# Flamingo block on one core: maxima of the second unit issued before other DMA work, flag steps moved between layer-norm steps

**Profiler page.** The page is one execution under the profiler, slowest core; times in us unless marked ns, Lnnn a source line. Parts: engine busy times, 40 slices in busy tenths (PEclk is TensorE's granted clock), DMA queues, the critical chain, the costliest instruction groups (busy, mean ns, idle before and its releaser), DMA issues.

```text
span 671.7 us, 17025 instructions
## 1 busy us (share of the span) xinstructions
PE 626.2 (93%) x6822; PEld 270.4 (40%) x6822; DVE 549.3 (82%) x652; ACT 547.8 (82%) x1092; POOL 276.7 (41%) x490
## 2 busy tenths in 40 slices
PE   6969988799999999999999999999999999999998
PEld 4755542233333333333333333333333333333487
DVE  6966767399999999999999999999999999984041
ACT  4736666499999999999999999999999999997453
POOL 3025334183438334842574266428442622270100
PEclk9979998599999999999999999999999999999899
DMA  8999968244262335335442534263424342000001
GB/s 303 312 312 311 330 240 243 54 85 102 52 173 51 99 61 165 64 86 117 107 100 50 141 83 100 54 171 66 108 53 131 58 105 53 3 2 2 1 25 41
DMA packets 47354, 77.52 MB, mean 115 GB/s; under 512 B 9871, under 2 KB 32439, under 8 KB 47274
## 3 DMA queue, kind: packets, MB, share of 16 engines
q1 hardware_dynamic: 45176, 71.35, 40.0%
q10 hardware_dynamic: 2098, 5.06, 2.4%
HBM read 49.54 MB, written 26.53 MB: 113 GB/s over the span
## 4 chain that ended last, share of the span: by engine, by line
PE 62%; DVE 19%; ACT 8%; issue 5%; SPq 3%; DMA 2%; POOL 0%; ACTq 0%; POOLq 0%; DVEq 0%
PE ps L1337 23%; DVE mx_part L1016 15%; PE ps L1319 12%; PE ps L1271 12%; ACT pt L878 7%; PE ps L1187 3%; PE ps L1179 3%; PE ps L1377 2%; PE ps L1390 2%; PE ps L1170 2%; DMA mx_scr<-mx_bf 1%; PE ps L1296 1%; PE ps L1359 1%; DVE mx_neg L1023 1%; SPq L432 1%
## 5 line engine op out<-in xcount | busy, mean ns | idle before, releaser
L1016 DVE TENSOR_REDUCE mx_part<-ps 128x2 f32<-128x800 f32 (+1 forms) x512 | 482.5, 988 | 61.4 <-PE ps L1271 51.5
L878 ACT ACTIVATE pt<-ps 128x512 f32<-128x512 f32 (+1 forms) x832 | 451.9, 596 | 62.7 <-PE ps L1319 49.5
L1337 PE MATMUL ps<-pt,v_op 128*32 128x256 f32 (+1 forms) x3328 | 270.1, 396 | 7.6 <-issue 7.6
L1319 PE MATMUL ps<-q_ops,k_op 54*128 54x256 bf16 (+1 forms) x1664 | 164.6, 277 | 13.2 <-DMA q_ops<-mx_scr 7.0
L1271 PE MATMUL ps<-k_op,q_ops 54*128 54x400 bf16 (+1 forms) x1024 | 175.0, 339 | 0.0
L1337 PEld LDWEIGHTS ps<-pt,v_op 128*32 128x32 f32 (+1 forms) x3328 | 66.7, 108 | 102.3 <-ACT pt L878 52.3
L1319 PEld LDWEIGHTS ps<-q_ops,k_op 54*128 54x128 bf16 (+1 forms) x1664 | 57.4, 96 | 110.5 <-ACT pt L878 81.9
L1271 PEld LDWEIGHTS ps<-k_op,q_ops 54*128 54x128 bf16 x1024 | 49.5, 93 | 122.0 <-issue 59.9
L633 POOL CAST mx_bf<-mx_t 8x128 bf16<-8x128 f32 x32 | 9.0, 283 | 187.9 <-ACT mx_t L844 176.7
L655 POOL TENSOR_TENSOR o_inv<-work,one_neg 128x8 f32<-128x8 f32 x32 | 52.8, 1649 | 20.4 <-ACT work L859 17.9
L602 POOL CAST k_pool<-k_pool 128x1601 bf16<-128x1601 f32 x7 | 10.7, 1523 | 57.0 <-DMA k_pool<-k_scr 47.0
(11 more groups left out here) (164 smaller groups left out, 442.6 us busy)
## 6 DMA issues: line engine op xcount, KB each, us to landing
k_scr<-k_pool SPq DMA_DIRECT2D x24, 400.2 KB, 5.4
k_op<-k_scr SPq DMA_DIRECT2D x64, 150.1 KB
k_op<-k_scr SPq DMA_DIRECT2D x64, 100.1 KB
v_scr<-v_op SPq DMA_DIRECT2D x8, 768.0 KB
q_ops<-q_scr SPq DMA_DIRECT2D x128, 48.0 KB
v_in<-v_scr SPq DMA_DIRECT2D x8, 768.0 KB
k_pool<-k_scr SPq DMA_DIRECT2D x7, 800.5 KB, 7.3
work<-in_ctx ACTq DMA_DIRECT2D x6, 768.0 KB
```

The costliest lines, as they stand in the source:

```text
L878: act.activation(pt[0:r, slot, hb * BANK:(hb + 1) * BANK], bank(step_bank(g, t, hb))[0:r, :], ACT.Exp).then_inc(exp_done, 1)
L1016: nc.vector.tensor_reduce(mx_part[:, g % 2, :, pr, qt, n], ps[:, 2 * (c % 2):2 * (c % 2) + 2, 0:hi - lo], AX.X, ALU.max).then_inc(s1_done, 1)
L1319: m = nc.tensor.matmul(outs[hb][:, pr, :], kv_k[half(hb, 0, KR), slot, pr, t * P:t * P + r], q2_op[half(hb, 0, KR), slot, pr, :], start=(a ...
L1337: m = nc.tensor.matmul(bank(PV_BANK)[32 * h:32 * h + 32, 0:S], v_op[0:r, g, t, h, :], pt[0:r, (KT * g + t) % 4, (h % 2) * BANK + (h // 2) ...
```

**Starting point.**

| what | value |
|---|---|
| median of 3 runs | 675.74 us (675.4 to 676.75) |
| the profiled execution: its time, its span | 673.45 us, 671.7 us |
| TensorE busy | 626.2 us (93%) |
| VectorE busy | 549.3 us (82%) |
| ScalarE busy | 547.8 us (82%) |
| GpSimd busy | 276.7 us (41%) |
| chain that ended last | PE 62%, DVE 19%, ACT 8%, issue 5%, SPq 3%, DMA 2% |

**Computes.**

```python
# x: (8, 256, 128), ctx: (8, 1601, 128), mask: (256, 1601), 16 heads of 8
q = split_heads(layernorm(x) @ Wq + bq)
k = split_heads(ctx @ Wk + bk)
v = split_heads(ctx @ Wv + bv)
scores = einsum('bhqd,bhkd->bhqk', q, k) / sqrt(8) + mask
attn = softmax(scores, axis=-1)
x = x + tanh(g_xattn) * (einsum('bhqk,bhkd->bhqd', attn, v) @ Wo + bo)
h = gelu(qat_lora_linear(layernorm(x), W_fc, ...))   # weights rounded to 8 bits, plus LoRA
x = x + tanh(g_ffn) * qat_lora_linear(h, W_proj, ...)
```

**Change tried.** SyncE's order ahead of the units changes: the store and load of the next keys (`store_k(1)`, `load_k(2)`) go ahead of `leave(6)`; the last two stores of queries and the fourth unit's rows and operands go behind `load_max(1)` into the loop over units; the loads of the feed-forward weights go from unit 1 to unit 3. On VectorE the second part of the layer norm is cut into mean, centring and squares, and the two steps of the flag are taken between them.

```diff
@@ SyncE
             leave(5)
-            leave(6)
-            store_q(2)
-            leave(7)
-            store_q(3)
             store_k(1)
             load_k(2)
-            first_rows(3)
-            load_unit(0, 3)
+            leave(6)
+            leave(7)
...
                 if u + 1 < G * B:
                     load_max(u + 1)
-                if u == 1:
+                if u == 0:
+                    first_rows(3)
+                    load_unit(0, 3)
+                if u in (1, 2):
+                    store_q(u + 1)
+                if u == 3:
                     load_ffn()
@@ VectorE
+            mean_x(0)
             center_x(0)
             square_x(0)
...
-            center_x(1)
+            mean_x(1)
             dve.wait_ge(flag_ps, 1)
             nc.vector.reduce_max(flag_t[:, :], bank(7)[0:1, 0:P], AX.X).then_inc(flag_row, 1)
             dve.wait_ge(flag_row, 1)
             nc.vector.tensor_copy(general_i[:, :], flag_t[:, :]).then_inc(flag_ready, 1)
-            square_x(1)
+            center_x(1)
             dve.wait_ge(flag_ps, 2)
             link(nc.vector.tensor_scalar(plain[:, :], bank(7)[:, 0:1], -1.0, 1.0, ALU.mult, ALU.add))
             dve.wait_ge(ext_in, 16)
             nc.vector.tensor_scalar(ext_sb[:, :], ext_sb[:, :], plain[0:XR, 0:1], None, ALU.mult).then_inc(ext_flag, 1)
+            square_x(1)
```

More of the change, by code:

```diff
@@ L923, in _, with mean_x @@
                 dve.sem_inc(s_, d_)
+            def mean_x(part):
+                lo, hi = (0, CT) if part == 0 else (CT, B * QT)
+                dve.wait_ge(xr_loaded if part else x_loaded, 16)
+                link(nc.vector.reduce_sum(ln_sum[:, lo:hi], x_sb[:, lo:hi, :], AX.X))
+                link(nc.vector.tensor_scalar(ln_mean[:, lo:hi], ln_sum[:, lo:hi], 1.0 / D, None, ALU.mult))
             def center_x(part):
                 lo, hi = (0, CT) if part == 0 else (CT, B * QT)
[L927 to L931, removed]
+                link(nc.vector.tensor_tensor(qn[:, lo:hi, :], x_sb[:, lo:hi, :], ln_mean[:, lo:hi].unsqueeze(2).to_broadcast([P, hi - lo, D]),
+                                             ALU.subtract))
             def square_x(part):
```

**Effect.** Faster: a run takes 1.3% less time than it did.

| | before | after |
|---|---|---|
| median | 675.57 us (675.21 to 676.75, 4 runs) | 667.22 us (664.15 to 668.7, 4 runs) |
| ratio, 95% interval | | 0.9865 (0.9831 to 0.9899) |
| profiled execution: its time, its span | 673.45 us, 671.7 us | 666.16 us, 664.4 us |
| TensorE busy | 626.2 us (93%) | 623.3 us (94%) |

The change makes the kernel 1.35% faster by this ratio; the two medians are 8.4 us apart, which alone would be 0.9876. Run again later, the same kernel gave 0.9913 (0.9887 to 0.9939), about 6 us.

The account below looks back on a forecast made before the run. TensorE was taken to bound nearly the whole kernel, through its idle time and clock. Gains of 8.5 us at the second unit and 2 us at the flag made 10.5: 675.7 - 10.5 = 665.2 us, range 661.5 to 669.5.

Parts of the forecast that it names:

- 7.05 us of idle go, and 2.5 us more by the clock: Second unit's maxima: earlier store removes TensorE's 7.05 us idle; the 0.50 clock over the next 9 us cost about 2.5 more.
- 1 us off for the fourth unit's rows: Fourth unit's rows, now behind the maxima at about 112 to 118 us: 1 us deducted for a short wait near 121.5.
- The danger: Fourth unit's rows or next batch's loads so late that TensorE stands 8 us or more: about 678 us; slower 0.03.
- TensorE resumes 3.3 us earlier at the flag, and 2 us of it reach the end: At the flag, VectorE's sum no longer stands ahead: TensorE resumes near 36.9 instead of 40.17; 2 of 3.3 us counted.
- key stores that gate ScalarE near 50 us: Stores issued at 41 us land some 9 us later with DMA saturated, so only 2 of the flag's 3.3 us count.
- the first part: Second unit's maxima: 7.05 us of idle and about 2.5 of low clock, less 1 for the fourth unit's rows: 8.5 us.

**Why the prediction was right, and where its steps missed.**

The forecast was a gain of 10.5 us, 665.2 us, between 661.5 and 669.5. Measured were 667.22 us, 8.4 us less than before by the medians (ratio 0.9865, 0.9831 to 0.9899), and about 6 us less when it was run again (ratio 0.9913, 0.9887 to 0.9939). The main mechanism was right, and one step failed.

**The main cause.** Before, TensorE stood idle for 7.05 us at the second unit's first scores. Their maxima were split at 107.6 us, but SyncE issued their store only at 115.20, behind two query stores, a key store and load, and the fourth unit's rows, and the load 5.05 us behind the store. After, the store is issued 0.02 us behind the split, its load 1.27 us behind the store, and the idle is zero. From the first unit's scores to the turn of the third unit's maxima the kernel takes 25.92 us instead of 35.68. SyncE's new order alone gives 667.13 us, ratio 0.9885 (0.9848 to 0.9923); VectorE's alone 674.2 us, 1.0017 (0.9994 to 1.004). So the gain is SyncE's.

**The step "7.05 us of idle go, and 2.5 us more by the clock" held in its mechanism; its second size was too small.** TensorE ran for 9 us at a granted clock of 0.50, its lower level of 1.2 GHz, right after the idle; after the change the same stretch has 1.00. "TensorE: Matmul & The Clock Gate" of the Trainium skill (Part 1: The HAM clock gate) says that activity releases the throttle and that idling brings back the half rate; the trace agrees, with 1.00 in the ten us before that idle and 0.50 behind it. The prediction counted five steps in these 9 us, and there are four, which take 5.4 us at the full clock. From the second unit's scores to the turn of the third unit's maxima the kernel takes 7.11 us instead of 10.81, so the low clock had cost 3.7 us. But at the start of the first unit it now costs more: from its scores to the turn of the second unit's maxima the mean clock fell from 0.77 to 0.61, and the time rose from 7.51 to 8.66 us. The whole, 35.68 - 25.92 = 9.76, came near the forecast 9.5 in part because these two errors cancel, which is luck.

The size also leans on one trace. With VectorE's new order and SyncE's old one the same part took 32.69 us, so the gain there is 6.8 to 9.8 us. In that trace the first unit's scores came 2.5 us later and the second unit's only 1.7 us: before the change the idle hides part of a delay from the first stage. After it nothing does, as the part takes 25.9 us in all five traces with SyncE's new order at the units.

**The step "1 us off for the fourth unit's rows" was too careful** for the whole change: its first chunk waits for nothing. The danger was real. With only those rows moved, and the query stores, the key store and the key load still ahead of the maxima, TensorE waited 2.45 us for the maxima and 3.47 us for these operands, and the kernel took 668.75 us, ratio 0.9909 (0.9878 to 0.9941). On the same chip the whole change took 669.29 us, ratio 0.9913 (0.9887 to 0.9939). So in time the whole change is not shown to be better than that one move.

**The step "TensorE resumes 3.3 us earlier at the flag, and 2 us of it reach the end" failed.** TensorE did resume 1.88 us earlier (38.29 for 40.17; 36.05 to 38.29 in five traces with VectorE's new order). It then stood 1.87 us before its first chunk, whose extra rows come by DMA, with the DMA engines nearly full (share 0.95 to 1.02 at 50 to 55 us, before and after). The first chunk began at 50.27, 51.64, 52.51 and 50.59 us in the four traces with VectorE's new order and the rows at their old place in SyncE's program, and at 50.72, 49.93 and 50.65 in the three with its old order. With the rows issued ahead it began at 48.28, and the kernel took 666.2 us, no different in time. The clock was low behind the wait as well: the next step ran at 0.63 instead of 1.00 and took 4.49 us instead of 3.00. So in the trace of the whole change the gain that was forecast as 2 us is 0.45 us at the first chunk and a loss of about 1 us some 4 us later. The prediction had named the full DMA engines, and took off 1.3 us for them where all had to go. It had looked at key stores that gate ScalarE near 50 us; what TensorE waited for were the extra rows, issued right behind such a store.

**What it left out.** It looked for what each move makes earlier and late at the second unit, and not at what the key store and load meet at their new place. They raised the DMA share at 84 to 97 us from 0.62 to 0.97, the first unit's maxima took 6.05 us to land instead of 3.28, ScalarE waited 4.1 us for them inside its program, and TensorE 2.04 us behind it. That wait of 1.7 to 2.0 us is there in all four traces that have the key store ahead, and in none of the four that have it at a later place. The stretch from the turn of the first unit's maxima to its scores takes 14.4 to 15.9 us in the first four and 11.8 to 12.6 in the others, so the cost is 2 to 4 us. In two of the four the clock fell behind that wait (0.73 up to the first scores), in the other two it stayed at 1.00 up to there.

**The sum of the two traces.** From the first unit's scores to the turn of the third unit's maxima the kernel is 9.76 us shorter, and the first stage 2.95 us longer: 0.45 earlier at the first chunk, 1.49 lost to the clock, 1.91 at the first unit's maxima. The rest is 0.5 us shorter. That makes 7.3 us, the difference of the spans (671.7 and 664.4), beside a forecast of 8.5 for the first part and 2 for the flag.

**What stays open.** With the key store put back behind the last batches the wait went, but the kernel took 665.88 us, ratio 0.987 (0.9835 to 0.9905), which is not apart from the whole change. The end of the first stage lay between 97.05 and 103.29 us in eight traces of seven kernels, and the last part, behind the last turn of maxima, took between 70.7 and 73.7 us. How much of that is difference from run to run was not tried; two traces of the whole change, taken in two series, differ by 1.6 and 2.5 us in these. The later query stores and the later loads of the feed-forward weights were never run by themselves.

**What to carry to other kernels.**

An engine that issues DMAs in program order is a queue: list what is ready first and who waits for it, and put the small transfer that gates TensorE ahead of the large ones that nobody wants yet. A large transfer that is moved out of the way lands somewhere else; read the DMA share of that stretch and who has a small transfer in flight there. Try the smallest move by itself: here moving one unit's rows gave 668.75 us and the whole new order 669.29 us on the same chip, which can't be told apart. A wait removed upstream of a stretch where DMA is full may only be stood out later, so follow it to the next transfer that the engine waits for before counting it.

**What the runs showed of the hardware.**

The landing of the same 6 KB store depended on what else was in the queues: the next issue came 1.27 us behind it with a DMA share of 0.02 (105 to 115 us, whole change), and 6.77 us behind it after two query stores, a key store and a key load (only the fourth unit's rows moved). "DMA: Bandwidth & Descriptors" of the Trainium skill (Latency and other measured facts) puts the fixed cost down to the memory's latency, smaller under lighter load; the direction agrees. It gives 2 us for an access at high load; the 6.77 us here hold the time behind other packets too, which no run split off. Here is the window of the kernel after:

```profile
105.00:115.00 10.00, 9.79 (x105) 3.13 (x103) 7.87 (x9) 7.68 (x16) 4.53 (x9) 0.84 0.02 4
```

The low clock does not go with the idle. From the first unit's scores to the turn of the second unit's maxima it was 0.77 over 7.51 us before and 0.61 over 8.66 us after. The time is 8.6 to 8.7 us in all five traces with SyncE's new order at the units, and 7.53 us at 0.77 with VectorE's new order alone; no run shows what makes the difference.

A wait of about 2 us can bring the low clock or not. After the waits of 1.87 to 5.63 us for the first chunk's rows, in four traces, the clock was 0.50 to 0.65 over the next 4.4 to 4.5 us; in the four with at most 0.56 us of wait there it stayed at 1.00. But after the waits of 1.71 to 2.04 us for ScalarE before the first unit it fell in two traces (0.73 up to the first scores) and stayed at 1.00 in two.
